# A decoder layer with routed experts: the second bias added by VectorE, one register per tile load, and two expert tiles moved into the last routing iteration

## The diff under test

1. b2 lies beside b1 in each expert's row of w2, repeated on all 128 partitions, and comes with the load of w2. TensorE's bias matmul and the split of b2 into three bf16 parts go; `keep_y` moves from ScalarE to VectorE and adds b2 as it empties the buffer.
2. The table holds the place of a tile's rows and its expert in one number; SyncE reads one register, takes both by `//` and `%`, and issues three loads per tile where it issued four.
3. `y_dram` holds the two results of a token side by side, and a batch is fetched by one DMA where it was two.
4. The last six batches: GpSimd weighs the first result, ScalarE the second, and VectorE adds both; before, VectorE did both with its gates.
5. `BESIDE` gets two tiles in iteration 16; the late loop has 23.
6. In all five engines' programs the order of the calls within an iteration is another.

```diff
-BESIDE = {11: 3, 12: 4, 13: 4, 14: 5, 15: 5}
+BESIDE = {11: 3, 12: 4, 13: 4, 14: 5, 15: 5, 16: 2}
...
             for m in range(TN // P):
-                eng.matmul(ps[:, m * D:(m + 1) * D], ones_b[0:NPIECE, :], b2_of(t), start=True, stop=False)
                 for f in range(FB):
                     last = eng.matmul(ps[:, m * D:(m + 1) * D], hidden[t % 2][:, f, m * P:(m + 1) * P],
-                                      w2_of(t)[:, f * D:(f + 1) * D], start=False, stop=(f == FB - 1))
+                                      w2_of(t)[:, f * D:(f + 1) * D], start=(f == 0), stop=(f == FB - 1))
...
-            ac.wait_ge("down", t + 1)
-            eng.activation(y[t % NY][:, :, :].rearrange("p m d -> p (m d)"), small.at("down", t)[:, 0:TN // P * D],
-                           ACT.Copy).then_inc(sem["y"], 1)
...
+            ve.wait_ge("down", t + 1)
+            eng.tensor_tensor(y[t % NY][:, :, :], small.at("down", t)[:, 0:TN].rearrange("p (m d) -> p m d", d=D),
+                              w2_of(t)[:, FB * D:FB * D + D].unsqueeze(1).to_broadcast([P, TN // P, D]),
+                              ALU.add).then_inc(sem["y"], 1)
...
-            x_at = eng.value_load(table[g][0:1, 1, i:i + 1], min_val=0, max_val=NE * STRIDE[g] // TN)
-            eng.dma_start(xs_of(t)[:, :, :], xs_dram[g][bass.ds(x_at * TN, TN), :].rearrange(
+            at = eng.value_load(table[g][0:1, i:i + 1], min_val=0, max_val=(NE * STRIDE[g] // TN + 1) * NE - 1)
+            expert = at % NE
+            eng.dma_start(xs_of(t)[:, :, :], xs_dram[g][bass.ds(at // NE * TN, TN), :].rearrange(
                 "(n p) d -> p n d", p=P)).then_inc(sem[event], 16)
-            expert = eng.value_load(table[g][0:1, 0, i:i + 1], min_val=0, max_val=NE - 1)
...
             eng.dma_start(w2_of(t), w2[bass.ds(expert * P, P), :]).then_inc(sem[event], 16)
-            eng.dma_start(b2_of(t), b2_dram[bass.ds(expert * NPIECE, NPIECE), :]).then_inc(sem[event], 16)
...
-            for k in range(2):
-                at = k * NT_ALL + b * S
-                eng.dma_start(yb[b][:, k, :, :], y_dram[at:at + S, :].rearrange("(m p) d -> p m d", p=P)).then_inc(
-                    sem[f"y_in_{b % 4}"], 16)
+            eng.dma_start(yb[b].rearrange("p k m d -> p (k m) d"),
+                          y_dram[b * 2 * S:(b + 1) * 2 * S, :].rearrange("(p n) d -> p n d", p=P)).then_inc(
+                sem[f"y_in_{b % 4}"], 16)
...
+            eng.tensor_tensor(yb[b][:, 0, :, :], yb[b][:, 0, :, :],
+                              gates[:, b, 0, :].unsqueeze(2).to_broadcast([P, ST, D]), ALU.mult).then_inc(
+                sem["weighed_0"], 1)
...
+                last = eng.activation(yb[b][:, 1, m, :], yb[b][:, 1, m, :], ACT.Copy, scale=gates[:, b, 1, m:m + 1])
...
+                eng.tensor_tensor(x3_all[:, b, :, :], x3_all[:, b, :, :], yb[b][:, k, :, :], ALU.add).then_inc(
+                    sem["combine" if k else "combine_0"], 1)
```

The order on TensorE, the part of it that the tiles stand in (the other engines' orders are changed to go with it):

```diff
-            times_v(a - 1, 7)
-            max_scores(a, 6)
-            values(a)
             turn_o(bb)
             turn_s(t[0])
             turn_s(t[1])
             max_scores(a, 7)
...
             up(t[0])
...
-            turn_attn(bb)
...
-            turn_x3(d - 1)
-            project(bb)
-            turn_s(t[2])
-            up(t[1])
...
+            up(t[1])
...
             max_scores(a + 1, 5)
+            times_v(a, 7)
+            max_scores(a + 1, 6)
+            values(a + 1)
```

More of the change, by code:

```diff
@@ L220, in program @@
     skipped, x_at_f = sb("skipped", [P, TMAX]), sb("x_at_f", [P, TMAX])
-    table = [sb(f"table_{g}", [1, 2, NT[g]], I32) for g in range(len(GROUPS))]
+    table = [sb(f"table_{g}", [1, NT[g]], I32) for g in range(len(GROUPS))]
+    expert_at = sb("expert_at", [1, TMAX])
     zero_at = [sb(f"zero_at_{g}", [1, NE], I32) for g in range(len(GROUPS))]
@@ L226, in program @@
     nothing = sb("nothing", [P, TN // P, DW])
-    b2p = [sb(f"b2p_{n}", [NPIECE, D], BF16) for n in range(NW)]
-    setup_or_hidden, ctx_r = sb("setup_or_hidden", [P, 4 * 1024 + 16]), sb("ctx_r", [P, 2 * NB * T2], F32R)
+    setup_or_hidden, ctx_r = sb("setup_or_hidden", [P, 2 * FB * TN + NW * W2]), sb("ctx_r", [P, 2 * NB * T2], F32R)
     taken = 0
@@ L240, in program @@
     hidden = [part_of(setup_or_hidden, FB * TN).rearrange("p (f s) -> p f s", f=FB) for n in range(2)]
-    w2_t = [part_of(setup_or_hidden, FB * D + FB) for n in range(NW)]
+    w2_t = [part_of(setup_or_hidden, W2) for n in range(NW)]
     taken = 0
@@ L258, in program @@
             v_cols[:, :, :, :].rearrange("p m h d -> p (m h d)"), probs[2][:, :, :].rearrange("p a s -> p (a s)")]
-    w2_late = [w2_t[(LATE + n) % NW] for n in range(NW)] + [r[:, 0:FB * D + FB] for r in late]
-    b2_late = [b2p[(LATE + n) % NW][:, :] for n in range(NW)]
-    b2_late += [r[0:NPIECE, FB * D + FB:FB * D + FB + D // 2].bitcast(BF16) for r in late]
+    w2_late = [w2_t[(LATE + n) % NW] for n in range(NW)] + [r[:, 0:W2] for r in late]
     xs_late = [xs[(LATE + n) % NW] for n in range(NW)] + [o_or_xs[:, n * ST * DW:(n + 1) * ST * DW].rearrange("p (m d) -> p m d", d=DW) for n in range(NW)]
     w1_raw, w1_split = sb("w1_raw", [P, FF]), sb("w1_split", [P, 2 * FF], F32R)
-    b2_sb, b2_parts, b2_rest = sb("b2_sb", [NE, D]), sb("b2_parts", [NE, NPIECE, D], BF16), sb("b2_rest", [NE, D])
     xb = sb("xb_sb", [P, 3, NPAIR])
@@ L619, in route @@
                 return
-            pe.wait_ge("bo_wr_b2", 48)
+            pe.wait_ge("bo_wr", 32)
             pe.wait_ge("x3t", b + 1)
@@ L667, in tensor_program @@
             max_scores(a, 7)
+            turn_attn(bb)
+            if j == -4:
+                fold(0, fxk, fxq)
+                fold(1, fxk, fxq)
+            warm(bb, "turn_x2")
             up(t[0])
-            if j == -4:
-                vectors()
-            turn_attn(bb)
+            turn_s(t[2])
+            turn_x3(d - 1)
             for n in UNITS.get(j, ())[0:1]:
@@ L678, in tensor_program @@
                     value_side(n)
-            turn_x3(d - 1)
+            up(t[1])
+            if j == -4:
+                vectors()
             project(bb)
-            turn_s(t[2])
-            up(t[1])
             turn_max(a)
+            route(c)
             turn_s(t[3])
-            route(c)
             turn_x(l)
+            up(t[2])
+            down(t[0])
             for n in UNITS.get(j, ())[1:2]:
@@ L689, in tensor_program @@
                 value_side(n)
-            up(t[2])
-            down(t[0])
-            warm(bb, "turn_x2")
+            warm(bb, "turn_p")
             rank(c)
-            up(t[3])
             turn_x2(bb)
             max_scores(a + 1, 0)
-            warm(bb, "turn_p")
             down(t[1])
             turn_p(d, 0)
-            down(t[2])
             turn_p(d, 1)
+            up(t[3])
             turn_p(d, 2)
             warm(bb, "rank")
+            down(t[2])
             turn_p(d, 3)
+            cross_scores(bb, 0)
+            qk(l)
+            key_scores(a, 0)
             turn_s(t[4])
-            cross_scores(bb, 0)
             down(t[3])
-            key_scores(a, 0)
-            qk(l)
             key_scores(a, 1)
@@ L716, in tensor_program @@
             cross_out(d)
+            if j == -4:
+                fold(2, fxv, fxo)
+                fold(3, fxv, fxo)
+                value_bias()
             max_scores(a + 1, 3)
             times_v(a, 0)
-            down(t[4])
             key_scores(a, 3)
@@ L724, in tensor_program @@
             key_scores(a, 5)
+            down(t[4])
             times_v(a, 3)
@@ L727, in tensor_program @@
             times_v(a, 4)
[L728 to L731, removed]
             key_scores(a, 7)
@@ L911, in gelu, with weigh_second @@
                 last = eng.activation(hidden[t % 2][:, f, :], ps[:, f * TN:(f + 1) * TN], ACT.Gelu,
-                                      bias=w2_of(t)[:, FB * D + f:FB * D + f + 1])
+                                      bias=w2_of(t)[:, FB * D + D + f:FB * D + D + f + 1])
             last.then_inc(sem["gelu"], 1)
[L915 to L918, removed]
-            ac.wait_ge("down", t + 1)
-            eng.activation(y[t % NY][:, :, :].rearrange("p m d -> p (m d)"), small.at("down", t)[:, 0:TN // P * D],
-                           ACT.Copy).then_inc(sem["y"], 1)
+        def weigh_second(b):
+            ac.wait_ge("gate_2", b + 1)
+            ac.wait_ge(f"y_in_{b % 4}", 16 * (b // 4 + 1))
+            for m in range(ST):
+                last = eng.activation(yb[b][:, 1, m, :], yb[b][:, 1, m, :], ACT.Copy, scale=gates[:, b, 1, m:m + 1])
+            last.then_inc(sem["weighed_1"], 1)
         def store_out(b):
@@ L930, in scalar_program @@
             keep_s(t[0])
-            apply_x3(d - 1)
             keep_s(t[1])
             keep_attn_t(bb)
+            keep_s(t[2])
+            keep_x3t(d - 1)
             for n in UNITS.get(j, ())[0:1]:
                 key_keep(n)
-            keep_x3t(d - 1)
+            gelu(t[0])
             if j == -2:
```

(164 more changed lines are left out.)

97 lines of the change are left out of this document (34 added, 63 removed).

## What the kernel has to compute

```python
x = x + self_attention(layernorm(x))                       # 16 heads of width 8
x = x + cross_attention(layernorm(x), ctx, ctx, mask)      # 16 heads of width 64, 64 context rows
x = x + ffn(layernorm(x))

def ffn(h):                                                # 8 experts, hidden width 512
    topk_values, topk_indices = top_k(h @ w_router.T, 2)
    cw = softmax(topk_values) placed at topk_indices
    for e in range(8):
        h1 = gelu(h @ w1[e].T + b1[e])
        mixed += cw[:, e] * (h1 @ w2[e].T + b2[e])
    return mixed
```

## The kernel as it stood

| | before |
|---|---|
| time, median of 3 runs | 820.78 us (820.56 to 824.44) |
| the profiled execution | 821.69 us |
| its span in the profile | 819.8 us |
| TensorE matmul busy | 705.0 us (86%), 5793 instructions |
| VectorE busy | 551.4 us (67%) |
| ScalarE busy | 427.8 us (52%) |
| GpSimd busy | 473.7 us (58%) |
| the chain that ended last | TensorE 57%, VectorE 18%, ScalarE 6%, DMA 6%, issue 6%, SyncE's queue 5% |

### One profiled run, no edit

How to read it: one execution, slowest core, us unless ns; L and a number is a source line. 1 busy time by engine, 2 the same in 40 slices (tenths; PEclk the granted TensorE clock), 3 DMA queues, 4 the chain that set the end, 5 groups by cost and what they waited for, 6 DMA issues and landing times.

```text
span 819.8 us, 16915 instructions
## 1 busy us (share of the span) xinstructions
PE 705.0 (86%) x5793; PEld 512.6 (63%) x5793; DVE 551.4 (67%) x1253; ACT 427.8 (52%) x798; POOL 473.7 (58%) x616
## 2 busy tenths in 40 slices
PE   2686789999999898988988889899899996999991
PEld 2562546657666575565655657575757885998781
DVE  8563878888888888888888874847344534446543
ACT  1125556665665745646546466656566452555450
POOL 1202245686686776966856654656566665754441
PEclk9676989999999988988989799999899997999996
DMA  4475774847757527345245278553243654767844
GB/s 158 84 206 160 197 171 129 224 134 200 190 176 201 140 75 179 106 100 140 78 89 137 85 239 209 140 157 111 80 162 83 190 156 138 204 191 237 235 127 116
DMA packets 127433, 125.67 MB, mean 153 GB/s; under 512 B 15684, under 2 KB 104668, under 8 KB 127348
## 3 DMA queue, kind: packets, MB, share of 16 engines
q1 hardware_dynamic: 118772, 114.42, 51.3%
q0 software_dynamic: 4992, 8.48, 3.0%
q10 hardware_dynamic: 3584, 1.70, 0.7%
HBM read 77.64 MB, written 48.34 MB: 154 GB/s over the span
## 4 chain that ended last, share of the span: by engine, by line
PE 57%; DVE 18%; ACT 6%; DMA 6%; issue 6%; SPq 5%; ACTq 2%; POOL 1%; DVEq 0%; POOLq 0%
PE small L651 11%; DVE max_a L1134 8%; PE small L582 7%; PE sums L503 6%; PE big L490 4%; PE big L350 4%; PE small L568 3%; PE big L351 3%; PE big L352 3%; PE big L364 3%; PE big L466 2%; ACTq L842 2%; PE small L649 2%; DMA k_stack<-parts_dram 1%; DMA buffer<-y_dram 1%
## 5 line engine op out<-in xcount | busy, mean ns | idle before, releaser
L1134 DVE TENSOR_REDUCE max_a<-big 128x4 f32<-128x1024 f32 x99 | 117.8, 1218 | 44.8 <-PE big L466 44.6
L849 ACT ACTIVATE probs<-big 128x1024 f32<-128x1024 f32 x112 | 108.5, 1032 | 70.7 <-PE big L490 70.5
L1537 POOL TENSOR_TENSOR buffer<-buffer,max_b 128x1024 f32<-128x1024 f32 x32 | 60.9, 1902 | 50.1 <-DVE max_b L1211 50.1
L503 PE MATMUL sums<-probs,v_cols 128*32 128x256 f32 x1024 | 84.8, 405 | 0.4 <-ACT probs L849 0.4
L1580 POOL DMA_INDIRECT xs_dram<-xn,slots x64 | 64.8, 1013 | 34.0 <-DVE slots L1293 19.0
L651 PE MATMUL small<-setup_or_hidden 128*128 128x128 f32 x544 | 80.9, 293 | 0.0
L651 PEld LDWEIGHTS small<-setup_or_hidden 128*128 128x128 f32 x544 | 67.8, 196 | 4.8
L1497 POOL TENSOR_TENSOR rstd_b<-moments_b,eps_col 128x2 f32<-128x2 f32 x32 | 6.3, 195 | 111.1 <-DVE moments_b L1178 111.0
L1590 POOL DMA_INDIRECT y_dram<-key_or_y,places x48 | 48.6, 1013 | 29.7 <-ACT key_or_y L920 12.1
L582 PE MATMUL small<-buffer 128*128 128x128 f32 x512 | 61.2, 278 | 0.0
L1545 POOL TENSOR_TENSOR buffer<-buffer,rec_b 128x1024 f32<-128x1024 f32 x32 | 60.8, 1900 | 0.4 <-DVE rec_b L1227 0.3
(11 more groups left out here) (278 smaller groups left out, 1923.3 us busy)
## 6 DMA issues: line engine op xcount, KB each, us to landing
fold_gh<-w_dram SPq DMA_DIRECT2D x21, 512.0 KB
setup_or_hidden<-w SPq DMA_DIRECT2D x34, 258.0 KB
buffer<-a_all SPq DMA_DIRECT2D x16, 512.0 KB
buffer<-u_all SPq DMA_DIRECT2D x16, 512.0 KB, 3.8
u_all<-buffer SPq DMA_DIRECT2D x30, 256.0 KB, 3.6
parts_dram<-parts SPq DMA_DIRECT2D x32, 192.0 KB, 3.8
q_stack<-parts_dram SPq DMA_DIRECT2D x32, 192.0 KB, 4.1
k_stack<-parts_dram SPq DMA_DIRECT2D x32, 192.0 KB, 4.7
```

Of the source, the lines that this page charges most:

```text
L503: last = eng.matmul(sums[32 * k:32 * k + 32, (h0 // 4) * S:(h0 // 4 + 1) * S], v_cols[:, m, h0 + k, :], probs[u % NPROB][:, PLACE[k], :], ...
L849: eng.activation(probs[u % NPROB][:, :, :].rearrange("p h s -> p (h s)"), big.at("key", b, u)[:, :], ACT.Exp, scale=SCALE_A).then_inc(sem[ ...
L1134: eng.tensor_reduce(max_a[:, m, h0:h0 + 4].rearrange("p (a half) -> p half a", half=2), big.at("max", b, u)[:, :].rearrange("p (half a t) ...
L1537: eng.tensor_tensor(s_b[:, m, :, :], s_b[:, m, :, :], max_b[:, m, :].unsqueeze(2).to_broadcast([P, NX, T2]), ALU.subtract).then_inc(sem["s ...
```

## A guess before measuring

TensorE was taken to set the pace where the change acts; the terms summed to -25 us, with the new order as zero, giving 796 us, range 780 to 812 us.

## Measured

The edit saved 3.9% of the run time.

| | before | after |
|---|---|---|
| time, median of 10 runs each | 820.67 us | 788.9 us (786.58 to 791.34) |
| ratio | | 0.9608, 95% interval 0.9587 to 0.9629 |
| span of the profiled execution | 819.8 us | 785.1 us |
| TensorE matmul busy | 705.0 us | 651.2 us |
| VectorE busy | 551.4 us | 569.7 us |

The kernel became 3.9% faster. The busy time of each engine by stretch, of the kernel after, that answers to the earlier trace rows: the stretch and its length, then the busy time and the number of instructions of each engine (PE is TensorE, PEld its weight loads, DVE VectorE, ACT ScalarE, POOL GpSimd), the granted clock of TensorE as a share of full speed, the DMA share and the GB/s.

A forecast was written before the change was run, and what follows sets the result against it.

The forecast's parts named there:

- The two bias matmuls of a tile: Late loop: one bias matmul is 0.16 us of a 4.14 us tile; without both, a tile takes about 3.8 us.
- The late loop: The loop's 23 tiles, where TensorE has no gap, each lose 0.31 us of bias matmuls: about -7 us.
- fewer issues on SyncE's queue: Late in the loop, fetches and tile loads queue on SyncE; fewer issues save about 3 us over two such stretches.
- The two tiles moved into iteration 16: They leave the loop (2 x 4.14 us), cost 2 us at the last routing, better clock returns 1: -7 us.
- The 21 tiles beside attention: Iterations 11 to 15: TensorE, 92% busy, loses 21 x 0.31 us = 6.5 us; counted as -5 us.
- The new order of the iterations before the tiles: Iterations -6 to 10, mostly a rotation of the loop, not priced: zero, some 10 us to either side.
- The work after the last tile: After the last tile, six fetches instead of twelve and weighing work shared by three engines save 3 us.
- The way to the other side: In some 20 iterations an engine waits in order for a result, 1.5 us each: 30 us, ending at 826 us.

## Looking back

### Why the prediction was right in its sum and wrong in most of its terms

The forecast of 796 us, 25 us less than before, and its range of 780 to 812 us held: 788.9 us were measured. The main cause is that the bias b2 left TensorE and, with its load, left SyncE's queue, while one register read per tile was saved there. The old kernel with only these three things taken out (no bias matmuls, no load of b2, one register per tile, b2 not added) took 787.63 us, the same as the kernel after within the intervals. The rest of the change cancels: 7 us are saved where only the new order acts, and the move of the two tiles gives 6 back. That the sum came within 7 us is in good part luck: the bias and the queue saved some 18 us more than forecast and the order 7, while the move came out 13 us the other way and the end of the kernel 4. The forecast's terms, one by one:

- **The two bias matmuls of a tile, forecast at 0.31 us together,** were mis-sized. The forecast read 0.16 us for one from its row in the chain of waits. The price is 0.35 us, since the eight matmul instructions behind it also took longer, 1.09 us instead of 0.89 (half of 1.78). A late tile went from 4.14 to 3.43 us. With a matmul of zeros of the same shape and type put in its place in the kernel after, a tile took 4.13 us again. The reading to make is the distance from tile to tile with and without the instruction, and not the length of the row.
- **The late loop, forecast at -7 us for the bias and -3 us for fewer issues on SyncE's queue,** gave 21.2 us: with only the three things above taken out of the old kernel, the stretch from the end of iteration 15 to the last matmul took 99.25 us instead of 120.47. Most of the miss is the price of the bias: 25 tiles x 0.71 us are 17.8 us. The 3 us for the queue are of the right size by estimate: 17.8 of 21.2 us leave 3.4, and TensorE's idle time in the stretch fell by 2.3 us, from 10.5 to 8.2. What the forecast did not see is that the first term hangs on the second. With the bias matmuls alone taken out, the stretch fell only by 2.8 us, and the idle time rose to 20.7 us; without the load of b2 it fell by another 11.9, and with one register read by another 6.6. SyncE had needed 4.49 us for a tile with a fetch, TensorE 4.14; a faster TensorE ran into the queue. A shorter queue with the price of the bias kept was run only together with the moved tiles (119.41 us with the bf16 matmuls of zeros), so its worth alone is not shown. The page "Trainium Kernel Development and Optimization" of the Trainium skill, section Key Constraints, says that issuing DMAs from several engines only saves the sequencer's issue time; in this loop that time was the limit, as the 4.49 us against 3.43 us show, though no run here issued from a second engine.
- **The two tiles moved into iteration 16, forecast at -7 us**, had the wrong sign. The kernel after without the move took 783.09 us, 5.8 us less. The forecast saw TensorE idle around the last routing and filled the hole, and it did not ask what the late tiles of the first group were covering: the zeroing and the first loads of the second group, which start only when the routing is done. With four such tiles instead of six, TensorE waited 6.9 us in one piece (0.2 us without the move), and the granted clock from 692 to 700 us, mostly behind that wait, was 0.58. The tiles did fill 2.3 us of the other waits there.
- **The 21 tiles beside attention, forecast at -5 us**, gave 14.1 us. With the bias matmuls alone taken out of the old kernel this stretch fell by 12.2 us; the forecast had used the 0.31 us here too.
- **The new order of the iterations before the tiles, taken as zero with some 10 us to either side,** goes with a gain of 7.2 us between batch 6 and batch 12. Of the changes listed only the order acts on the work there, and every kernel with the old order took 198 to 199 us for it, every one with the new order 190 to 191; the order was not changed by itself, so this is inferred. The same 1504 matmul instructions, before and after (columns as above):

```profile
281.15:479.44 198.29, 176.00 (x1504) 115.91 (x1500) 165.91 (x357) 107.66 (x169) 141.84 (x192) 0.89 0.46 117
281.28:472.40 191.12, 161.50 (x1504) 106.64 (x1500) 162.27 (x358) 109.21 (x168) 142.28 (x193) 0.96 0.52 131
```

  They were busy for 14.5 us less at a higher granted clock (0.96, not 0.89), but TensorE's idle time grew by 7.3 us, so the clock is not the whole account. Which call's place matters was not tried.
- **The work after the last tile, forecast at -3 us**, came to +0.7. The fetches are issued faster, but the first one still left 5.5 us after the last matmul (5.1 before), since it waits for GpSimd's last four scatters, and VectorE's twelve adds took 6.8 us, hardly less than its 24 weighings with 7.4. Sharing the work left VectorE's part as long as it had been.
- **The way to the other side**, VectorE waiting in order for `down` before the sums of attention, did not come: the stretch with the 21 tiles became shorter, and behind it TensorE's waits for what VectorE takes over came to 3.1 us.

### What to carry to other kernels

Price an instruction by the distance between repetitions of its loop. When two engines run a loop at nearly the same pace, here TensorE at 4.14 us and SyncE at 4.49, relieving TensorE alone brought 2.8 us and both together 21; count the issues and the register reads of the queue before crediting a saving on the engine that looks busiest. Before filling a hole with work taken from a later place, ask which wait that work was hiding there.

### What the runs showed of the hardware that was not expected

A single bf16 matmul of 3 rows and 128 columns among float32 matmuls cost 0.35 us, more than a whole float32 one of 128 rows at 0.22 us. TensorE was shown as busy for 20.00 of 20 us in the late loop both before, at 4.14 us a tile, and after, at 3.43. The Trainium skill, page "Trainium Kernel Development and Optimization", section Performance Expectations, calls the busy time of matmuls a bad metric for how close a kernel is to the roofline (the best that the hardware allows), because matmuls are pipelined, and this case agrees. On SyncE, one register read ahead of a load cost 0.55 us (1.16 - 0.61), nearly as much as a whole further load with its issue (4.49 - 3.89 = 0.60 us). A round without a fetch fell by as much, from 2.85 to 2.34 us; the one shown with a fetch fell by less, from 3.89 to 3.54.
